# Slot rounds: key scaling made to wait for both attention halves, first loads split, two spare products; linear attention's output products moved by four steps

## What was changed

In the linear attention the first four output steps of the chunk before go between the projections and the attention groups, and the later ones are each shifted by four; the last piece has four steps instead of eight. In the slots, the loads of context quads 2 and 3 move from the block of the weights to behind the store of the row factors. GpSimd waits in each unit for both attention halves of that unit before it scales keys. TensorE runs two products into an unused bank in each unit, behind the product for the GRU's hidden part.

```diff
--- before.py
+++ after.py
@@ -956,12 +956,15 @@
 
         def step(c, k):
             projections(c, k)
+            if inside(c - 1, NLC):
+                if inside(c - 2, NLC):
+                    pe.wait_ge(y_added, c - 1)
+                pe.wait_ge(out_kept, c * NT)
+                outputs(1 - k, 0, 4)
             for g in range(NT):
                 attend(c, g)
                 if g % 2 == 1 and inside(c - 1, NLC):
-                    if g == 1 and inside(c - 2, NLC):
-                        pe.wait_ge(y_added, c - 1)
-                    outputs(1 - k, 4 * (g - 1), 4 * (g + 1))
+                    outputs(1 - k, 4 * g, min(4 * g + 8, LH))
 
         pe.wait_ge(w_loaded, 64)
         for c in range(NLC):
@@ -1368,7 +1371,7 @@
                 sp.dma_start(ih[:, :, :], d["s_ihT"]).then_inc(w_loaded, 16)
                 sp.dma_start(hh_w[:, :, :], d["s_hhT"]).then_inc(w_loaded, 16)
                 sp.wait_ge(pad_set, 1)
-                for k in range(4):
+                for k in range(2):
                     load_media(sp, 4 * k, 0, k, first_loaded[k])
                 sp.wait_ge(w_loaded, 80)
 
@@ -1438,6 +1441,8 @@
             sp.wait_ge(rows_stored, 16)
             for k in range(4):
                 load_rows(sp, 4 * k, k)
+                if k >= 2:
+                    load_media(sp, 4 * k, 0, k, first_loaded[k])
 
         def first_keys(pool, first, last):
             for b in range(first, last):
@@ -1541,7 +1546,7 @@
     r_bank, z_bank = banks[0][:, 0:HS], banks[1][:, 0:HS]
     hn_bank, xn_bank = banks[0][:, HS:], banks[7][:, HS:]
     turned_bank = [banks[5], banks[2]]
-    query_bank, score_bank = banks[1][:, HS:], banks[4]
+    query_bank, score_bank, spare_bank = banks[1][:, HS:], banks[4], banks[3][:, 0:HS]
     mix_bank = [banks[6][:, 0:D + 1], banks[6][:, HS:HS + D + 1]]
     both_mixes = banks[6][:, :].rearrange("p (q c) -> p q c", q=2)
     update_bank, msq_bank = banks[7][:, 0:HS], banks[6][:, 3 * P + 16:3 * P + 18]
@@ -1605,6 +1610,7 @@
                 invert_norm(u)
                 if isinstance(u, int) and u == 0:
                     first_keys(pool, GB // 2, GB)
+                pool.wait_ge(attn_ready, 2 * u + 2)
                 for n, b in coming(g, i):
                     prepare(g + 1, 1 - p, b)
 
@@ -1690,6 +1696,8 @@
                 if inside(u - 1, UN):
                     pe.wait_ge(tanh_r_ready, u)
                 pe.matmul(hn_bank, hh_w[:, 2, :], sl, start=True, stop=True).then_inc(hn_ready, 1)
+                for _ in range(2):
+                    pe.matmul(spare_bank, ident[:, :], hh_w[:, 0:2, :].rearrange("p g c -> p (g c)"), start=True, stop=True)
                 pe.wait_ge(hn_kept, u + 1)
                 pe.matmul(r_bank, hh_w[:, 0, :], sl, start=True, stop=False)
                 if inside(u + 1, UN):
```

## What the kernel has to compute

```python
# linear attention: 64 heads of 64, per token
q = relu(x @ Wq) * SCALE ; k = relu(x @ Wk) ; v = x @ Wv      # [b, s, 64, 64]
kv = einsum('bsid,bsjd->bsdj', k, v)
out = einsum('bsid,bsdj->bsij', q, kv) / (einsum('bsid,bsd->bsi', q, k.sum(axis=2))[..., None] + EPS)
return out.reshape(b, s, 64 * 64) @ Wo + bo

# slot attention: slots are the layer-normed tokens, P is the context
Pn = rmsnorm(P, input_norm_w) ; k_proj = Pn @ Wk.T ; v_proj = Pn @ Wv.T
for _ in range(3):
    sn = rmsnorm(slots, slot_norm_w)
    q_proj = sn @ Wq.T
    scores = einsum('bkd,bmd->bkm', q_proj, k_proj) * SCALE
    attn = softmax(scores, axis=-2)                           # over the slots
    attn = attn / (sum(attn, axis=-1, keepdims=True) + EPS)
    updates = einsum('bkm,bmd->bkd', attn, v_proj)
    slots = gru_cell(updates, slots, ...)
```

## Where the time went without the edit

| what | before |
|---|---|
| time, median of 3 runs | 2722.15 us |
| the profiled execution: its time, its span | 2726.19 us, 2723.2 us |
| busy share over the span: TensorE, VectorE, ScalarE, GpSimd | 90%, 60%, 41%, 27% |
| linear attention, 830 to 1780 us: TensorE busy, granted clock | 906.72 of 950 us, 0.98 |
| slot rounds, 1900 to 2300 us: TensorE busy, granted clock | 316.32 of 400 us, 0.88 |
| slot rounds, 1900 to 2300 us: VectorE, ScalarE, GpSimd busy | 288.62, 175.77, 200.12 us |

### Profiler output for the unedited kernel

The page is one execution under the profiler, slowest core; times in us unless marked ns, Lnnn a source line. Parts: engine busy times, 40 slices in busy tenths (PEclk is TensorE's granted clock), DMA queues, the critical chain, the costliest instruction groups (busy, mean ns, idle before and its releaser), DMA issues. The chain is left out here.

```text
span 2723.2 us, 80429 instructions
## 1 busy us (share of the span) xinstructions
PE 2452.9 (90%) x32396; PEld 1900.6 (70%) x32396; DVE 1627.0 (60%) x4015; ACT 1117.5 (41%) x2893; POOL 729.5 (27%) x1567
## 2 busy tenths in 40 slices
PE   6999999989999999999999999785688888768988
PEld 4888888873446899999999999432455556543644
DVE  2777777756885444444444444174577777775954
ACT  2878787861001223223222222311444444434556
POOL 0777777740000000000000000000654444403620
PEclk7999999999999999999999999797888888887989
DMA  2111111116000000000000000103333333300000
GB/s 77 36 33 31 32 31 32 32 44 189 1 1 7 7 14 9 9 9 14 9 9 15 9 9 7 41 1 89 113 94 95 94 94 103 85 1 8 3 9 31
DMA packets 74025, 104.02 MB, mean 38 GB/s; under 512 B 5384, under 2 KB 62992, under 8 KB 72720
## 3 DMA queue, kind: packets, MB, share of 16 engines
q1 hardware_dynamic: 73744, 99.80, 12.4%
HBM read 91.00 MB, written 8.65 MB: 37 GB/s over the span
## 5 line engine op out<-in xcount | busy, mean ns | idle before, releaser
L982 ACT COPY a_v_sb<-banks 128x512 f32<-128x512 f32 x256 | 169.1, 661 | 546.5 <-PE banks L909 546.5
L998 DVE SCALAR_TENSOR_TENSOR a_q_sb<-banks,a_ks_sb 128x512 f32<-128x512 f32 x256 | 177.1, 692 | 266.9 <-PE banks L909 266.9
L909 PE MATMUL banks<-a_xnc_sb,xT_sb 128*64 128x128 f32 x4096 | 269.8, 274 | 7.3 <-DMA a_xnc_sb<-a_xn 6.7
L909 PE MATMUL banks<-a_xnc_sb,a_wv_sb 128*64 128x128 f32 x4096 | 268.6, 273 | 0.0
L1088 POOL COPY e_share_sb<-e_weight_sb 128x32 f32<-128x32 f32 (+1 forms) x8 | 1.6, 212 | 989.1 <-SPq L1043 921.9
L952 PE MATMUL banks<-a_out_sb,a_wo_sb 64*128 64x128 f32 x4096 | 261.2, 278 | 0.9 <-DVE a_xc_sb L1019 0.9
L952 PEld LDWEIGHTS banks<-a_out_sb,a_wo_sb 64*128 64x128 f32 x4096 | 238.1, 188 | 9.2 <-DVE a_out_sb L1008 1.0
L909 PEld LDWEIGHTS banks<-a_xnc_sb,xT_sb 128*64 128x64 f32 x4096 | 233.4, 138 | 9.9 <-issue 8.2
L909 PEld LDWEIGHTS banks<-a_xnc_sb,a_wv_sb 128*64 128x64 f32 x4096 | 233.9, 137 | 0.0
L786 PE MATMUL banks<-a_xn_sb,a_wk_sb 128*64 128x512 f32 x1024 | 221.7, 596 | 2.4 <-PEq L97 2.4
L803 DVE SCALAR_TENSOR_TENSOR a_acc_sb<-banks,a_acc_sb 128x512 f32<-128x512 f32 x248 | 171.6, 692 | 41.5 <-PE banks L786 41.5
(11 more groups left out here) (292 smaller groups left out, 5023.6 us busy)
## 6 DMA issues: line engine op xcount, KB each, us to landing
s_keysT_sb<-ctxT SPq DMA_DIRECT2D x32, 516.0 KB
s_row_rstd_sb<-s_key_rows SPq DMA_DIRECT2D x32, 516.0 KB, 10.2
x_raw_sb<-ctx SPq DMA_DIRECT2D x128, 128.0 KB, 2.1
s_raw_sb<-ctx SPq DMA_DIRECT2D x32, 510.0 KB
a_wo_sb<-a_wo SPq DMA_DIRECT2D x2, 2048.0 KB, 32.8
xT_sb<-xT SPq DMA_DIRECT2D x1, 2048.0 KB, 7.8
a_wk_sb<-a_wk SPq DMA_DIRECT2D x1, 2048.0 KB, 10.0
a_x<-xT_sb SPq DMA_DIRECT2D x1, 2048.0 KB, 14.6
```

The costliest lines, as they stand in the source:

```text
L909: last = pe.matmul(bank[r * LD:(r + 1) * LD, i * LN:(i + 1) * LN], w[:, h * LD:(h + 1) * LD], xnc[k][:, r, :], start=True, stop=True)
L982: act.copy(v[:, :, g * HB:(g + 1) * HB], v_bank[g % 2][:, :].rearrange("p (h n) -> p n h", n=LN)).then_inc(v_kept, 1)
L998: dve.scalar_tensor_tensor(q[:, :, g * HB:(g + 1) * HB], q_bank[g % 2][:, :].rearrange("p (h n) -> p n h", n=LN), 0.0, sums, ALU.max, ALU. ...
```

## On the chip

Run time went up by 6.8%.

The changed kernel takes 2907.05 us (median of 4 runs, 2905.1 to 2908.06) against 2721.89 us before (4 runs): 1.068 times as long, 95% interval 1.066 to 1.070. It is slower by 185 us.

What follows compares the result with a forecast made beforehand. Bounds: TensorE in the linear attention, a chain through several engines in the slot rounds. Sum: 2722 - 12 - 11 + 197 - 8 + 30 = 2918 us; stated 2912 us, range 2865 to 2970.

Steps and rivals of the forecast that it cites:

- the terms for the slot rounds: Slot rounds: 197 us of stalls added, 8 us taken off for VectorE, 30 us added for more time at 1.2 GHz.
- the gain ahead of them: Ahead of the slot rounds: about 12 us less in the linear attention and about 11 us less from the first loads.
- the clock: Slot rounds: TensorE idles 5 us more per unit; 30 us allowed for more time at 1.2 GHz.
- The main cause: Slot rounds: GpSimd waits for both attention halves, then scales, so the next unit's norm and ScalarE's score copy come later.
- The stall of one unit: Slot rounds: score copy 5.1 us later with three keys, 6.6 us with four; units without keys lose about 0.6 us.
- The last group: Slot rounds, last of eight groups: loses 4 us, beside 27.6 us for each of the other seven.
- 197 us of stalls: Slot rounds: seven groups lose 27.6 us each, 193 us, and the last loses 4 more.
- 8 us off for VectorE: Slot rounds: VectorE gets back perhaps 8 us of contention with GpSimd.
- The spare products: Slot rounds: the two products fit into a wait but hardly make up for TensorE's added idling; no separate size given.
- The linear attention: Four output steps move into TensorE's 0.80 us idle time before the first attention product, in 15 chunks: about 12 us less.
- The split first loads: First loads: two quads ahead instead of four; row store, row loads and first scaling 5 to 15 us earlier: about 11 less.
- The other side: Slot rounds: scaling hides under other waits without delaying the norm on the chain that counts; about 2690 us, faster 0.04.

## Afterwards

### Why the prediction was right in its direction and cause, and what stays open in its sizes

The forecast was 2912 us in a range from 2865 to 2970; 2907.05 us were measured. The cause was named rightly. The added-up sum was 2918 us, and no reason was given for stating 6 us less. The close hit is in part luck: the terms for the slot rounds came out 12 us too large and the gain ahead of them 2 us too small, and one of those terms, the clock, was an allowance without a working.

**The main cause.** GpSimd runs in order, and the new wait for both attention halves stands between one unit's slot norm and its key scaling. The next unit's norm, which ScalarE needs for its score copy, thus comes behind three or four scaled keys. With the wait taken out and all else kept the kernel took 2676.85 us, 230 us less than the changed one. With the wait kept and the norm merely put ahead of it, it took 2664.02 us, 243 us less. So it is the order of norm and scaling, not the waiting or late keys.

**The stall of one unit** was forecast as 5.1 us with three keys and 6.6 us with four. Measured in a unit after: the copy starts 5.22 us behind the second half against 0.20 us before, which is 5.02 us more. With nine more spare products in each stall, which kept the granted clock at 0.98, the units of the fourth group behind three keys took 14.3 to 14.6 us and the one behind four 15.9, against 9.3 us for the shortest unit without a stall: 5.0 to 5.3 and 6.6 us. These terms are right. The last group, which scales no keys, was to lose 4 us; its five distances from score copy to score copy add up to 50.8 us before and 50.6 after, so on balance it lost nothing.

**The sum of the stalls and the clock.** The forecast put 197 us of stalls into the slot rounds, took 8 us off for VectorE and added 30 us for more time at 1.2 GHz, 219 us together. From the first to the last score copy the kernel took 712.5 us against 505.5, 207 us more. How the 12 us divide over the terms was not measured, as no run holds the kernel before at full clock. What bears on it:

- With nine more spare products in each stall, that stretch took 642.9 us at a granted clock of 0.98 instead of 0.83, 69.6 us less. That is nearly the whole price of the low clock in the changed kernel. The forecast's 30 us were for what is added to the kernel before, which already ran at 0.88.
- What the kernel before paid can be estimated from the kernel without the wait: there two spare products per unit raised the clock from 0.87 to 0.95 and took 27.7 us off the same stretch (509.1 to 481.4 us). By this estimate the added cost of the clock was at most about 42 us (69.6 - 27.7), and the stalls less VectorE's gain at least 165 us (642.9 - 505.5 + 27.7), where 30 and 189 were forecast.
- These two are bounds, as the estimate goes up to 0.95 and not to 1.00; what the rest of the way is worth would bring both nearer to the forecast. In the fourth group of the kernel before, a unit at a granted clock of 1.00 took 9.3 us, and two at 0.81 took 10.9 us each, though the contention of VectorE with GpSimd may differ between them too.

**What the stall does to the clock.** In the changed kernel TensorE idles 4.82 us in the stall, and the first eight products behind it take 1.09 us; with TensorE kept busy through the stall they take 0.64 us. The same kind of pair of products is slow in the first part of the unit and fast in the second, here with the windows that give the granted clock (the third number from the right):

```profile
2036.84 1.06 PE L1689 MATMUL banks<-s_slots_sb,s_hh_w_sb 128*128 128x256 f32 x2
2040.15 0.59 PE L1698 MATMUL banks<-s_slots_sb,s_hh_w_sb 128*128 128x256 f32 x2
```

```profile
2034.00:2039.00 5.00, 4.91 (x22) 3.56 (x23) 2.14 (x4) 1.10 (x4) 0.00 (x0) 0.50 0.00 0
2040.50:2045.00 4.50, 3.94 (x46) 2.60 (x44) 4.22 (x12) 1.79 (x5) 0.00 (x0) 1.00 0.00 0
```

The Trainium skill says in "TensorE: Matmul & The Clock Gate", section "What's actually happening", that the array runs at 1.2 GHz unless recent activity releases the gate, and at 2.4 GHz after it; the trace agrees, with 0.50 and 1.00 of full speed behind the stall and these durations for the same products.

**The spare products** were said to fit into a wait and hardly to make up for the idling. Right: taken out of the changed kernel they moved it from 2907.05 to 2909.11 us. The forecast did not put a price on them without the stall. There they are worth 23 us (2699.85 without, 2676.85 with, both without the wait), with the clock at 0.87 and 0.95.

**The linear attention** was forecast at 12 us less. The idle time without a named releaser ahead of the attention products fell from 13.3 us (17 times) to 1.5 us (twice) over all chunks, and everything ahead of the slots' preparation came 10.8 us earlier in the trace.

**The split first loads** were forecast at 11 us less. The stretch from the first load of the preparation to the first score copy fell from 53.8 to 39.7 us, 14.1 us less; it took 39 to 41 us in every run with the split loads. The row store, which stood behind four quads of loads, was issued 26.0 us after that first load before and 11.2 us after it now. This gain was read from the traces and not measured by a run of its own.

**The other side**, about 2690 us if the norm is not delayed, was well placed: without the wait the kernel takes 2677 us, and with the norm ahead of the wait 2664 us.

### What to carry to other kernels

Before a wait is put into an in-order engine, list what else that engine does behind it and who needs that: here a 0.69 us norm, stuck behind 4.5 us and more of unhurried scaling in 35 of 48 units, cost most of 230 us, and issuing it ahead of the same wait turned the loss into a gain (2664.02 against 2721.89 us). A stall on a chain that TensorE shares is paid twice here, once as waiting and once as products at half clock behind it; price the second from the durations of the same products at both levels, and against what the kernel before already pays for its own low clock. Two products per unit into an unused bank paid where there was no long stall (23 us here) and bought nothing beside one (2909.11 without, 2907.05 with); nine more that filled the stall brought back 69 us.

### What was not expected of the hardware

- Of the 230 us between the changed kernel and the one without the wait, 69 came back when the clock was kept up (0.98, against 0.95 without the wait): idling of about 5 us per unit slowed products for a good part of each unit behind it. In the fourth group three distances from the first score copy of one unit to that of the next fall from 16.6 to 16.9 us to 14.3 or 14.4 us when TensorE is kept busy through the stall.
- VectorE's instructions whose inputs both come from SBUF lose time beside GpSimd's scaling, and the scaling does too. From the kernel before:

```profile
2066.65 0.95 DVE L1817 SCALAR_TENSOR_TENSOR s_old_twice_sb<-s_tanh_z_sb,s_slots_sb 128x256 f32<-128x256 f32 x1
2067.28 1.00 POOL L1351 TENSOR_TENSOR s_keys_sb<-s_raw_sb,s_key_rstd_sb 86x384 f32<-86x384 f32 x1
2067.63 0.93 DVE L1820 TENSOR_TENSOR s_new_share_sb<-s_new_share_sb,s_cand_sb 128x256 f32<-128x256 f32 x1
2068.25 0.90 POOL L1345 TENSOR_TENSOR s_keysT_sb<-s_keysT_sb,s_row_rstd_sb 128x258 f32<-128x258 f32 x1
```

  Elsewhere in the same trace, at 2105.99 and 2105.30, the same two scaling instructions took 0.83 and 0.73 us. The last update of the slots, over its 48 times (duration in ns: least, median, most), before and then after:

```profile
L1822 DVE SCALAR_TENSOR_TENSOR s_slots_sb<-s_old_twice_sb,s_new_share_sb x48: 424/425/934, 1942.6 to 2442.5; 128x256 f32<-128x256 f32 x24, 128x256 f32 x24
```

```profile
L1830 DVE SCALAR_TENSOR_TENSOR s_slots_sb<-s_old_twice_sb,s_new_share_sb x48: 424/424/426, 1917.6 to 2624.9; 128x256 f32<-128x256 f32 x24, 128x256 f32 x24
```

```profile
L1814 DVE TENSOR_TENSOR s_cand_in_sb<-s_cand_in_sb,banks x48: 420/420/422, 1940.9 to 2441.0; 128x256 f32<-128x256 f32 x48
```

  The most falls from 934 to 426 ns once the scaling runs in the stall, while VectorE has little to do. The third line, of the kernel before, reads one input from a bank and is never stretched. The Trainium skill names this in "GPSIMD Engine Reference", section "Specifications": the two engines share their SBUF interfaces, and VectorE's instructions with two SBUF inputs contend for them. The trace agrees, with 934 against 425 ns at worst.
- With the norm first, scaling behind both halves is 13 us faster than scaling without the wait (2664.02 against 2676.85 us). VectorE was busy 381.20 us in it, against 389.68 without the wait, over the slot rounds. How much of the 13 us is less contention and how much a shift of the units against each other was not separated.
